# Softmax weights of a graph convolution in PSUM, with three banks instead of four for fetched rows

## The diff under test

The weights `wt` move from SBUF to a PSUM bank of their own, bank 7, which until now was the fourth bank for fetched rows. ScalarE's exponential writes them there, and every VectorE instruction that reads them (the multiply, their sum over the slots, the rescaling of `sum_c` and `den`) reads PSUM. TensorE and ScalarE turn over three banks for the fetched rows. Nothing else differs.

```diff
-PSB = 4
+PSB = 3
...
-        ps_got = [bank[1], bank[5], bank[6], bank[7]]
+        ps_got, ps_w = [bank[1], bank[5], bank[6]], bank[7]
...
-            sc, sh, wt = [bb(name, [P, MC + 1, HEADS]) for name in ("sc", "sh", "wt")]
+            sc, sh = [bb(name, [P, MC + 1, HEADS]) for name in ("sc", "sh")]
+            wt = ps_w[:, 0:(MC + 1) * HEADS].rearrange("p (s h) -> p s h", h=HEADS)
```

## The computation

```python
def gat_conv(x, src, dst, W, a_src, a_dst, b):
    h = (x @ W).reshape(n, H, D)
    e_src = jnp.sum(h * a_src, axis=-1)
    e_dst = jnp.sum(h * a_dst, axis=-1)
    e = jax.nn.leaky_relu(e_src[src] + e_dst[dst], 0.2)
    m = jax.ops.segment_max(e, dst, num_segments=n)
    w = jnp.exp(e - m[dst])
    denom = jax.ops.segment_sum(w, dst, num_segments=n)
    alpha = w / (denom[dst] + 1e-16)
    out = jax.ops.segment_sum(h[src] * alpha[:, :, None], dst, num_segments=n)
    return out.reshape(n, H * D) + b
h1 = gat_conv(x, src, dst, W1, a_src1, a_dst1, b1)
h2 = gat_conv(h1, src, dst, W2, a_src2, a_dst2, b2)
h3 = gat_conv(h2, src, dst, W2, a_src2, a_dst2, b2)
return jax.nn.log_softmax(h3, axis=1)
```

## Where the time went without the edit

| | before |
|---|---|
| median of three runs | 9388.75 us |
| profiled execution | 9388.33 us |
| its span | 9386.6 us |
| GpSimd busy | 5437.2 us (58%) |
| VectorE busy | 4711.1 us (50%) |
| TensorE matmul busy | 2407.4 us (26%) |
| ScalarE busy | 1375.2 us (15%) |
| gathers into `land_a` of the convolutions (L2123) | 1014, mean 1437 ns |
| gathers into `land_r` (L2138) | 744, mean 1082 ns |
| large multiply by the weights (L2204) | 75, mean 5225 ns |
| copies of an overflow turn (`rows_r`) | 93 |

### Its profile

The page is one execution under the profiler, slowest core; times in us unless marked ns, Lnnn a source line. Parts: engine busy times, 40 slices in busy tenths (PEclk is TensorE's granted clock), DMA queues, the critical chain, the costliest instruction groups (busy, mean ns, idle before and its releaser), DMA issues. The chain is left out here.

```text
span 9386.6 us, 86247 instructions
## 1 busy us (share of the span) xinstructions
PE 2407.4 (26%) x13871; PEld 1745.5 (19%) x13872; DVE 4711.1 (50%) x11034; ACT 1375.2 (15%) x3118; POOL 5437.2 (58%) x5485
## 2 busy tenths in 40 slices
PE   4250355555454333332233312222000000000000
PEld 3140132333222223332233211121000000000000
DVE  9578344444444545555555456665455555222222
ACT  0110011111111122221222212222111111000000
POOL 0101254554444467775677667776677766577766
PEclk9999999999999855555555555555555555555555
DMA  0021143333233334454444533345222222222212
GB/s 18 24 54 19 42 83 77 86 82 76 81 75 77 77 86 88 88 80 83 89 88 88 73 81 77 69 71 59 49 55 56 53 55 53 40 48 49 47 45 45
DMA packets 367915, 606.98 MB, mean 65 GB/s; under 512 B 204086, under 2 KB 226275, under 8 KB 367739
## 3 DMA queue, kind: packets, MB, share of 16 engines
q0 software_dynamic: 172320, 399.83, 25.9%
q1 hardware_dynamic: 161098, 166.66, 5.6%
q10 hardware_dynamic: 34449, 40.02, 1.4%
HBM read 528.97 MB, written 25.36 MB: 59 GB/s over the span
## 5 line engine op out<-in xcount | busy, mean ns | idle before, releaser
L2123 POOL DMA_INDIRECT land_a<-table,run_now x1014 | 1457.1, 1437 | 353.4 <-issue 274.1
L1884 POOL DMA_INDIRECT land_a<-table,idx_a x936 | 920.8, 984 | 348.1 <-issue 221.4
L1884 POOL DMA_INDIRECT land_b<-table,idx_b x936 | 908.1, 970 | 347.6 <-issue 219.6
L1884 POOL DMA_INDIRECT land_c<-table,idx_c x912 | 902.5, 990 | 334.2 <-issue 199.1
L2138 POOL DMA_INDIRECT land_r<-table,idx_r x744 | 805.0, 1082 | 271.8 <-issue 197.7
L1322 PE MATMUL bank<-ident,hid 128*128 128x128 f32 x175 | 78.2, 447 | 2973.7 <-PEq L1321 2973.7
L2352 PE MATMUL bank<-tab,oh 128*128 128x136 bf16 x5850 | 606.3, 293 | 476.1 <-PEq L2349 476.1
L1997 PE MATMUL bank<-rel,onehot 64*128 64x128 f32 x1856 | 510.9, 451 | 622.2 <-PEq L1995 606.8
L2352 PEld LDWEIGHTS bank<-tab,oh 128*128 128x128 bf16 x5850 | 569.5, 135 | 527.8 <-issue 525.3
L1997 PEld LDWEIGHTS bank<-rel,onehot 64*128 64x128 f32 x1856 | 449.9, 324 | 950.9 <-issue 950.9
L1322 PEld LDWEIGHTS bank<-ident,hid 128*128 128x128 f32 x175 | 31.9, 182 | 3071.2 <-issue 3071.2
(11 more groups left out here) (400 smaller groups left out, 6334.2 us busy)
## 6 DMA issues: line engine op xcount, KB each, us to landing
loc<-el_loc SPq DMA_DIRECT2D x78, 800.0 KB
rows_r<-land_r SPq DMA_DIRECT2D x93, 544.0 KB, 3.0
typ<-el_typ SPq DMA_DIRECT2D x232, 128.0 KB, 3.0
attr<-in_edge_attr ACTq DMA_DIRECT2D x75, 343.8 KB
land_a<-table,run_now POOLq DMA_INDIRECT x1014, 2.6
land_a<-table,idx_a POOLq DMA_INDIRECT x936, 2.5
land_b<-table,idx_b POOLq DMA_INDIRECT x936, 2.5
land_c<-table,idx_c POOLq DMA_INDIRECT x912, 2.8
```

What stands on the lines that cost most here:

```text
L1884: pool.indirect_dma_start(rows_of(x, h, width)[:, n, :], None, source, bass.IndirectOffsetOnAxis(ap=idx[x][:, c:c + 1].bitcast(U32), axis= ...
L2123: pool.indirect_dma_start(land_a[:, c, :], None, source, bass.IndirectOffsetOnAxis(ap=run_now[:, c:c + 1].bitcast(U32), axis=0)).then_inc( ...
```

## Forecast, written ahead of the run

GpSimd's serial gathers were taken to set the convolution passes' pace, until VectorE sets the end in the third. Savings of 270 us (first two) and 112 us (third), together put at 380 us, gave 9010 us, range 8970 to 9080.

## Timing with the edit

The edit saved 3.9% of the run time.

The changed kernel takes 9017.7 us (median of 8 runs, 9015.81 to 9022.17) against 9386.89 us before (8 runs beside them, 9383.98 to 9389.14): ratio 0.9608, 95% interval 0.9597 to 0.9618, or 369 us less.

A forecast was written before the change was run, and what follows sets the result against it.

The forecast's parts named there:

- The lock and its price: Large multiply: reading two SBUF operands locks out a gather; weights in PSUM cut it from 5.78 to 0.95 us, 4.83 per block.
- The sign named beforehand: First pass: a 0.69 us multiply with one PSUM operand begins inside a gather that still takes 0.95 us.
- GpSimd as the pace of the first two passes: First two convolutions: GpSimd's serial gathers set each block's pace; 5.4 us off each of 50 blocks, 270 us.
- one figure for every block: First two convolutions: the same 5.4 us saving was counted for each of 50 blocks, covered by VectorE's idle 7.79 us.
- The overflow's 0.56 us per block: Overflow's multiply: it holds a gather for 1.51 us instead of 0.95; ending that saves another 0.56 us per block.
- The limit in the third pass: Third convolution: about 4.5 us saved per block before VectorE sets the end, 25 blocks, 112 us.
- The bank given up: Fetched rows: one bank fewer delays them by about one group of matmuls, hidden by the wait for landed rows.

## Looking back

### Why the prediction was right

The main cause: with the softmax weights in SBUF, the multiply of rows by weights read two operands from SBUF and held up a gather of GpSimd in 67 of the 75 blocks, which then took 5.25 to 5.97 us instead of 0.95, and GpSimd's row of gathers set the pace of the convolution passes. With the weights in PSUM the gathers go on through the multiply. With both copies of the weights written, the kernel took 9410.18 us when the multiply alone read SBUF and 9048.24 us when the multiply alone read PSUM, beside 9407.52 us for the kernel before.

- **The lock and its price: right.** The lock is GpSimd's being held while VectorE reads two operands from SBUF. It was said that a gather inside the multiply would fall from 5.78 us to 0.95. In the changed kernel 298 gathers begin inside the large multiplies, up to five in one, and none takes more than 1.00 us; the multiply keeps its length (5225 and 5221 ns). The Trainium skill, "SBUF — State Buffer", section "Who interferes with whom", says that a VectorE instruction with two SBUF inputs contends with a GpSimd instruction that reads SBUF. The traces agree with that, for gathers whose indices lie in SBUF: 5.78 us with two SBUF inputs, 0.95 with one. The sign named beforehand was weaker than the claim: a multiply with one PSUM operand that began 0.67 us after a gather of 0.95 us. A gather that has already begun goes on beside two SBUF inputs as well. In this block of the kernel before, the first gather takes 0.99 us, and only the next one is held:

```profile
4219.60 0.99 POOL L2123 DMA_INDIRECT land_a<-table,run_now  x1 [0.87 <-POOLq L2120]
4220.89 5.33 POOL L2123 DMA_INDIRECT land_a<-table,run_now  x1 [0.30 <-issue]
```

```profile
4220.19 5.22 DVE L2204 TENSOR_TENSOR prod<-rows,wt 128x4864 f32<-128x4864 f32 x1 [5.32 <-DVEq L2203]
```

- **GpSimd as the pace of the first two passes: right.** 5.4 us for each of 50 blocks were forecast, 270 us, covered by VectorE's 7.79 us of idle time. Measured were 122.6 and 121.9 us, 244.5 together, and that idle time fell to 2.66 us in the same block. A step is the time from one large multiply to the next. An overflow turn handles 8 further slots of a block's rows, and most blocks have one. The 38 steps of the first two passes with one overflow turn shrank from 40.05 us on average to 34.73, by 5.32: for these blocks the figure was right.
- **The term that was too large: one figure for every block.** In the eight blocks of the first two passes with two overflow turns, GpSimd stands waiting for the overflow's landing buffer when the multiply starts, so the lock holds only part of its length against GpSimd's work. In such a block of pass 2, timeline of the kernel before:

```profile
4431.81 5.22 DVE L2204 TENSOR_TENSOR prod<-rows,wt 128x4864 f32<-128x4864 f32 x1 [8.12 <-DVEq L2203]
...
4433.86 3.23 POOL L2134 COPY idx_r<-run_now 128x8 int32 x1 [6.30 <-POOLq L2133]
...
4486.26 5.22 DVE L2204 TENSOR_TENSOR prod<-rows,wt 128x4864 f32<-128x4864 f32 x1 [8.12 <-DVEq L2203]
```

  and of the changed one:

```profile
4306.98 5.22 DVE L2205 TENSOR_TENSOR prod<-rows,bank 128x4864 f32<-128x4864 f32 x1 [8.09 <-DVEq L2204]
...
4308.99 0.19 POOL L2135 COPY idx_r<-run_now 128x8 int32 x1 [6.23 <-POOLq L2134]
...
4357.43 5.22 DVE L2205 TENSOR_TENSOR prod<-rows,bank 128x4864 f32<-128x4864 f32 x1 [8.08 <-DVEq L2204]
```

  The index copy gives back 3.04 us (3.23 - 0.19), and the step shrinks by 4.0 us (54.45 to 50.45); where the rest comes from was not followed. In the first block of each of these passes, with three overflow turns, a gather was held for 5.27 and 5.97 us, but the step shrank by 1.07 and 0.57 us only: GpSimd comes earlier to the second overflow turn and waits longer for the landing buffer there. In pass 2 that wait, in brackets, went from 7.07 to 15.65 us, before first:

```profile
4333.68 0.22 POOL L2134 COPY idx_r<-run_now 128x8 int32 x1 [7.07 <-POOLq L2133]
```

```profile
4212.38 0.22 POOL L2135 COPY idx_r<-run_now 128x8 int32 x1 [15.65 <-POOLq L2134]
```

  These ten steps save 30.4 us together where 54 had been counted. That is 23.6 of the 25.5 us missing in the first two passes.
- **The overflow's 0.56 us per block: too large, as far as the runs show.** With the overflow's weights alone back in SBUF the kernel took 9058.25 us, 19 us more than the change by the ratios (0.9628 against 0.9608, intervals that overlap); its steps of blocks with one overflow turn in the first two passes took 35.01 us on average, 0.28 more than the change's. A gather let off the overflow's short multiply is followed by one that meets the fold behind it, the adding of the products by halves, which reads SBUF twice: 0.94 and 1.42 us, where it had been 1.51 and 0.95.
- **The limit in the third pass: right in kind for 15 of 25 blocks, a little short.** About 4.5 us per block were forecast until VectorE sets the end, 112 us. In the block from which this was read, the thirteenth of the pass, VectorE does set it now: the exponential by which ScalarE finishes a block there follows VectorE's input by 0.18 us, where it had come 4.65 us behind. Measured were 121.4 us over the pass's 24 steps. In the five blocks with more than one overflow turn the copy of the landed rows still sets the end, with the exponential 3.4 to 4.7 us behind VectorE's input, so the limit does not hold there, and four of these steps saved 6.3 to 7.5 us. One of them after the change:

```profile
5343.58 0.29 DVE L1442 TENSOR_SCALAR tmp<-tmp,col 128x128 f32<-128x128 f32 x1
5346.38 1.68 ACT L2288 ACTIVATE rows<-land_a 128x1768 f32<-128x1768 f32 x1 [8.79 <-DMA land_a<-table,run_now]
5348.54 0.31 ACT L1485 ACTIVATE tmp<-tmp 128x128 f32<-128x128 f32 x1 [0.49 <-ACTq L1484]
```

  The steps of blocks with one overflow turn saved 2.8 us at the least, near the start of the pass, and up to 5.9 late in it. In a late block before the change the last gather's rows were copied 3.26 us after its issue ended, in the thirteenth 1.65 us, so there was more to hide; in the last five blocks the copy sets the end again, with the exponential 0.25 to 1.85 us behind. The two copies in the kernel before, the thirteenth block first:

```profile
6041.71 0.94 POOL L2123 DMA_INDIRECT land_a<-table,run_now  x1 [0.30 <-issue]
...
6044.30 1.68 ACT L2287 ACTIVATE rows<-land_a 128x1768 f32<-128x1768 f32 x1 [8.83 <-DMA land_a<-table,run_now]
```

```profile
6461.49 0.94 POOL L2123 DMA_INDIRECT land_a<-table,run_now  x1 [0.30 <-issue]
...
6465.69 1.68 ACT L2287 ACTIVATE rows<-land_a 128x1768 f32<-128x1768 f32 x1 [10.43 <-DMA land_a<-table,run_now]
```

  Why the landing grew late in the pass was not looked into.
- **The bank given up: right.** It was said to be hidden. With three banks alone, and the weights in SBUF as before, the time was 1.0001 of the kernel before.

So the 382 us summed up for the three passes were 365.9 from multiply to multiply, and 7.0 more behind the last: the first two passes were put 25.5 us too high and the third 9.4 too low, or 16.4 with the last block's finish. The total came out nearer than its parts because these errors have opposite signs; that is luck.

### What to carry to other kernels

Where GpSimd's instructions set the pace, look in the timeline for those that end just after a long VectorE instruction with two SBUF inputs. If one of these inputs is small and written anew each time, try writing it to PSUM: here that freed GpSimd for the length of that instruction and left VectorE's own time as it was (5225 and 5221 ns). Price it block by block, since here it paid in full only where GpSimd had work to issue at that moment and did not wait for a buffer afterwards, and little where the next instruction of the same kind caught the gather it freed.

### What the runs showed of the hardware that was not expected

- The lock holds a plain copy on GpSimd as well: an integer copy of 8 columns took 3.23 us while the multiply ran, and 0.19 us once the multiply read PSUM.
- Two large SBUF inputs are not the only form that holds a gather. VectorE's one-hot compare reads one large SBUF tensor, of 16-bit numbers, and one number per partition. In the kernel before, 19 gathers began inside such a compare, and each ended 0.81 to 0.84 us after it, much as the gather in the large multiply ended 0.85 us after that. What in the compare does it was not tested. One of them:

```profile
5222.90 1.05 DVE L2164 TENSOR_SCALAR oh<-loc,iota_p 128x3200 bf16<-128x3200 f16 x1 [0.27 <-DVEq L2163]
5223.23 1.54 POOL L2138 DMA_INDIRECT land_r<-table,idx_r  x1 [0.30 <-issue]
```

- The sum of the weights over the slots, which reads them at a stride of 8 elements, is quicker from PSUM than from SBUF. Its two shapes went from 687 and 258 ns to 467 and 216. With the multiply alone on PSUM and this sum back on SBUF they took 688 and 259 ns. Groups of VectorE in the convolution passes, before and then after:

```profile
L2207 DVE TENSOR_REDUCE sum_w<-wt 128x8 f32<-128x304 f32 x75 | 51.5, 687 | 0.0
```

```profile
L2208 DVE TENSOR_REDUCE sum_w<-bank 128x8 f32<-128x304 f32 x75 | 35.0, 467 | 0.0
```

- The granted clock of TensorE fell at another place in the profiled execution with the overflow's weights in SBUF: in the fifth fortieth of the span, where the changed kernel kept the high level through the first fourteen. TensorE's busy tenths in the first four slices are the same in both pages (4, 1, 6 and 0). The pages' clock rows, the changed kernel first:

```profile
PEclk9999999999999955555566555555555555555555
```

```profile
PEclk9999555555555555655565555555555555555555
```

  The two levels are 2.4 and 1.2 GHz. The early fall is not a mark of that edit: over this execution the granted clock is 0.575 of full speed on average, and it is 0.573 and 0.574 in two of ten executions of the changed kernel, too, and 0.700 to 0.702 in the other eight. Those two took 9015.81 and 9017.41 us, the others 9015.83 to 9022.17, so an average that low costs nothing that can be seen in this program.
